# Projections cut into pieces, new stage orders, and upper parts multiplied first, in a four-stage graph network on one core

### What does this kernel compute?

```python
x = x + gcn0(relu(layernorm(x)), adj)   # 2 layers
x = x + att1(relu(layernorm(x)), adj)   # 12 heads, bias 2*adj
x = x + att2(relu(layernorm(x)), adj)   # 12 heads, bias adj
x = x + gcn3(relu(layernorm(x)), adj)   # 2 layers

# gcn0, one layer: three 384x384 projections of h
u = (h @ (h @ Wl.T).T) on and above the diagonal, (h @ (h @ Wr.T).T) below it
a = exp(u / sqrt(384)) * adj;  a = a / sum(a)
h = relu(layernorm(a @ (h @ Wlin.T + b)) * ln_a + ln_b)

# att: q, k, v, out projections, softmax over the 64 nodes of a graph
p = softmax(q @ k.T * 384 ** -0.5 + bias);  o = (p @ v) @ Wo.T + bo

# gcn3, one layer: three projections of h, for the parts above, on and below the diagonal
a = softmax(h @ h.T / sqrt(384)) * adj;  a = a / sum(a)
h = relu(layernorm(upper(a) @ hl + diag(a) * hs + lower(a) @ hr))
```

### Which lines change?

Projections are cut into pieces that are steps of their own: `ml`, `mr` and `k` into three (one per output block), `lin` and `w0`, `w1`, `w2` into two. Inside each product all terms with `t_hi` come first and those with `t_lo` last, and the wait for `t_lo` moves from ahead of the product to between them in `ml`, `mr`, `q` and `w0`; likewise `o_lo` in `out`, and the two halves of the swapped tokens in `w1`. In the attention stages VectorE's `soft` becomes three steps, `s`, `soft` and `abs`. All lists are replaced, also those between stages. The second and the last round are written out ahead of and behind the loop. GpSimd still multiplies all softmax weights by their factor, as before. The operations and their sizes stay as they were. Cut to its core:

```diff
--- before.py
+++ after.py
 GCN0_ORDERS = [
-    "aT_1.0' mr_1.1' hT_0.0 agg_1.0' u_1.1' lin_1.1' mr_0.0 aT_1.1' ml_0.0 hT_0.1 u_0.0 lin_0.0 aT_0.0 "
-    "agg_1.1' agg_0.0 ml_0.1 mr_0.1 hT_1.0 u_0.1 lin_0.1 aT_0.1 agg_0.1 ml_1.0 mr_1.0 hT_1.1 lin_1.0 "
-    "u_1.0 ml_1.1",
+    "aT_0.0' ml0_0.1' agg_0.0' ml1_0.1' mr0_0.1' ml2_0.1' mr1_0.1' mr2_0.1' hT_1.0' lin0_0.1' u_0.1' "
+    "lin1_0.1' mr0_1.0' ml0_1.0' aT_0.1' ml1_1.0' agg_0.1' ml2_1.0' mr1_1.0' mr2_1.0' lin0_1.0' hT_1.1' "
+    "u_1.0' lin1_1.0' ml0_1.1' ml1_1.1' mr0_1.1' mr1_1.1' aT_1.0' mr2_1.1' ml2_1.1' hT_0.0 agg_1.0' "
+    "u_1.1' lin0_1.1' ml0_0.0 ml1_0.0 mr0_0.0 ml2_0.0 mr1_0.0 mr2_0.0 lin1_1.1' aT_1.1' u_0.0 agg_1.1' "
+    "hT_0.1 lin0_0.0 lin1_0.0",
...
 ATT_ORDERS = [
-    "k.1' pt0.0' pt2.0' pt1.0' pv0.0' pv1.0' pv2.0' hT.0 scores.1' q.0 out.0' v.0 k.0 pt0.1' pt1.1' "
-    "pt2.1' pv0.1' pv1.1' pv2.1' hT.1 scores.0 q.1 out.1' v.1",
-    "exp.0' k.1' pt0.0' pt2.0' pt1.0' norm.0 pv.0' hT.0 q.0 exp.1' norm.1 k.0 pt0.1' pt1.1' pt2.1' pv.1' "
-    "hT.1 q.1",
-    "stat.0 pv.0' hT.0 soft.1' out.0' stat.1 fac.1' v.0 pv.1' hT.1 soft.0 out.1' fac.0 v.1",
-    "stat.0 xb.1' bias.1' stat.1 p.1' xb.0 bias.0 p.0",
+    "k1.1' pt0.0' k2.1' pv0.0' pt1.0' pt2.0' scores.1' pv1.0' pv2.0' hT.0 q.0 out.0' v.0 k0.0 k1.0 pt0.1' "
+    "k2.0 pt1.1' pt2.1' pv0.1' pv1.1' pv2.1' hT.1 scores.0 q.1 out.1' v.1 k0.1",
+    "norm.0 pv.0' hT.0 q.0 exp.1' norm.1 pt0.1' pt1.1' pt2.1' k.0 pv.1' hT.1 q.1 exp.0 pt0.0 k.1 pt1.0 "
+    "pt2.0",
+    "stat.0 v.1' s.1' pv.0' hT.0 soft.1' abs.1' stat.1 out.0' fac.1' v.0 pv.1' hT.1 s.0 soft.0 abs.0 "
+    "out.1' fac.0",
+    "xb.0' bias.1' p.0' stat.0 xb.1' stat.1 p.1' bias.0",
 ]
 GCN3_ORDERS = [
-    "hT_1.1' w2_1.0' u_1.1' aT_1.0' w0_1.1' hT_0.0 w1_1.1' u_0.0 agg_1.0' aT_1.1' w2_1.1' w0_0.0 hT_0.1 "
-    "w1_0.0 agg_1.1' aT_0.0 w2_0.0 u_0.1 agg_0.0 w0_0.1 w1_0.1 hT_1.0 aT_0.1 w2_0.1 u_1.0 agg_0.1 w0_1.0 "
-    "w1_1.0",
+    "w01_0.1' w10_0.1' hT_1.0' w11_0.1' w20_0.1' w21_0.1' w00_1.0' agg_0.1' u_1.0' w01_1.0' w10_1.0' "
+    "w11_1.0' hT_1.1' w20_1.0' w21_1.0' u_1.1' aT_1.0' w00_1.1' w01_1.1' hT_0.0 agg_1.0' u_0.0 aT_1.1' "
+    "w10_1.1' w11_1.1' w20_1.1' w00_0.0 w21_1.1' w01_0.0 w10_0.0 hT_0.1 w11_0.0 agg_1.1' aT_0.0 w20_0.0 "
+    "w21_0.0 u_0.1 agg_0.0 aT_0.1 w00_0.1",
...
@@ -180,8 +186,10 @@
     round_of(1)
     if meanwhile is not None:
         meanwhile()
-    with eng.Fori(2, ITER) as r:
+    round_of(2)
+    with eng.Fori(3, ITER - 1) as r:
         round_of(r)
+    round_of(ITER - 1)
 
 
 def run_between(line, ended, begun):
@@ -210,14 +218,17 @@
     return not isinstance(i, int) or i > 0
 
 
-def exact_product(nc, out, terms):
-
-
-
-    for k, (lhs_hi, lhs_lo, rhs_hi, rhs_lo) in enumerate(terms):
-        nc.tensor.matmul(out, lhs_hi, rhs_hi, start=(k == 0), stop=False)
-        nc.tensor.matmul(out, lhs_hi, rhs_lo, start=False, stop=False)
-        last = nc.tensor.matmul(out, lhs_lo, rhs_hi, start=False, stop=(k == len(terms) - 1))
+def exact_product(nc, out, terms, tokens_stay=False, tokens_lo_made=None):
+
+
+
+    pairs = [(w, t_hi) for w_hi, w_lo, t_hi, _ in terms for w in (w_hi, w_lo)]
+    pairs += [(w_hi, t_lo) for w_hi, _, _, t_lo in terms]
+    for k, (w, t) in enumerate(pairs):
+        if k == 2 * len(terms) and tokens_lo_made is not None:
+            tokens_lo_made()
+        last = nc.tensor.matmul(out, t if tokens_stay else w, w if tokens_stay else t,
+                                start=(k == 0), stop=(k == len(pairs) - 1))
     return last
...
-            def ml(s, i):
-                weights_made(pe, g, phase, 3 * l + LEFT, i)
-                pe.wait_ge(dve_done[s], DV[s](f"t_lo_{l}", i))
-                project_T(bufs[s], bufs[s].rows[l], LEFT).then_inc(pe_done[s], 1)
...
-            def lin(s, i):
-                b = bufs[s]
-                weights_made(pe, g, phase, 3 * l + LIN, i)
-                pe.wait_ge(act_done[s], AC[s](f"ml_{l}", i))
-                for t in range(T):
+            def project_T(s, i, out, m, o):
+                b = bufs[s]
+
+                def tokens_lo_made():
+                    pe.wait_ge(dve_done[s], DV[s](f"t_lo_{l}", i))
+                return exact_product(nc, out[:, o], [
+                    (g.w_hi[:, SLOTS[phase][3 * l + m], c, o * P:(o + 1) * P], g.w_lo[:, SLOTS[phase][3 * l + m], c, o * P:(o + 1) * P],
+                     b.t_hi[:, c], b.t_lo[:, c]) for c in range(C)],
+                    tokens_lo_made=tokens_lo_made if o == 0 else None)
+
+            def ml(o):
+                def stage(s, i):
+                    if o == 0:
+                        weights_made(pe, g, phase, 3 * l + LEFT, i)
+                        pe.wait_ge(dve_done[s], DV[s](f"t_hi_{l}", i))
+                    mm = project_T(s, i, bufs[s].rows[l], LEFT, o)
+                    if o == C - 1:
+                        mm.then_inc(pe_done[s], 1)
+                return stage
...
+            def lin(t):
+                def stage(s, i):
+                    b = bufs[s]
+                    if t == 0:
+                        weights_made(pe, g, phase, 3 * l + LIN, i)
+                        pe.wait_ge(act_done[s], AC[s](f"ml_{l}", i))
                     at = slice(t * P, (t + 1) * P)
                     mm = exact_product(nc, b.ps[:, 2 * l + t, 0:FEAT], [
-                        (b.t_hi[:, c, at], b.t_lo[:, c, at], g.w_hi[:, SLOTS[phase][3 * l + LIN], c], g.w_lo[:, SLOTS[phase][3 * l + LIN], c])
-                        for c in range(C)])
-                mm.then_inc(pe_done[s], 1)
+                        (g.w_hi[:, SLOTS[phase][3 * l + LIN], c], g.w_lo[:, SLOTS[phase][3 * l + LIN], c], b.t_hi[:, c, at], b.t_lo[:, c, at])
+                        for c in range(C)], tokens_stay=True)
+                    if t == T - 1:
+                        mm.then_inc(pe_done[s], 1)
+                return stage
...
-        def soft(s, i):
+        def scores(s, i):
             b = bufs[s]
             dve.wait_ge(pe_done[s], PE[s]("scores", i))
             dve.wait_ge(pool_done[s], PO[s]("bias", i))
@@ -964,11 +996,18 @@
                 b.ps[:, :, 0:C * P].rearrange("p r (c k) -> p r c k", c=C),
                 b.bias[:].rearrange("p t k -> p (t k)").unsqueeze(1).unsqueeze(1)
                 .broadcast_to([P, HPC, C, T * NODES]), ALU.add).then_inc(dve_done[s], 1)
+
+        def soft(s, i):
+            b = bufs[s]
             wait_own(s, "s", i)
             nc.vector.tensor_reduce(b.max[:], b.s_rows, AX.X, ALU.max).then_inc(dve_done[s], 1)
             wait_own(s, "max", i)
             nc.vector.tensor_tensor(b.e_rows, b.s_rows, b.max[:].unsqueeze(2).broadcast_to([P, HT, NODES]),
                                     ALU.subtract).then_inc(dve_done[s], 1)
+
+        def absolute(s, i):
+            b = bufs[s]
+            wait_own(s, "s", i)
             nc.vector.tensor_reduce(b.absmax[:], b.s_rows, AX.X, ALU.max, apply_absolute_value=True)\
                 .then_inc(dve_done[s], 1)
...
         def q(s, i):
-            pe.wait_ge(dve_done[s], DV[s].all(i, ("t_lo", 0), ("o_lo", 1)))
+            pe.wait_ge(act_done[s], AC[s]("t_hi", i))
+            if later(i):
+                pe.wait_ge(dve_done[s], DV[s]("o_lo", i - 1))
             if started(i, before_att):
                 pe.wait_ge(before.dve_done[s], before.DV[s]("o_lo", ITER - 1))
             weights_made(pe, g, phase, WQ, i)
-            project_T(bufs[s], bufs[s].ps_row, WQ).then_inc(pe_done[s], 1)
-
-        def k(s, i):
-            pe.wait_ge(dve_done[s], DV[s].all(i, ("t_lo", 0), ("xout", 1)))
-            if started(i, before_att):
-                pe.wait_ge(before.dve_done[s], before.DV[s]("xout", ITER - 1))
-            weights_made(pe, g, phase, WK, i)
-            project_T(bufs[s], bufs[s].ps_row2, WK).then_inc(pe_done[s], 1)
+
+            def tokens_lo_made():
+                pe.wait_ge(dve_done[s], DV[s]("t_lo", i))
+            project_T(bufs[s], bufs[s].ps_row, WQ, tokens_lo_made=tokens_lo_made).then_inc(pe_done[s], 1)
+
+        def k(c):
+            def stage(s, i):
+                if c == 0:
+                    pe.wait_ge(dve_done[s], DV[s].all(i, ("t_lo", 0), ("xout", 1)))
+                    if started(i, before_att):
+                        pe.wait_ge(before.dve_done[s], before.DV[s]("xout", ITER - 1))
+                    weights_made(pe, g, phase, WK, i)
+                mm = project_T(bufs[s], bufs[s].ps_row2, WK, chunks=(c,))
+                if c == C - 1:
+                    mm.then_inc(pe_done[s], 1)
+            return stage
...
-            pe.wait_ge(dve_done[s], DV[s].all(i, ("o_lo", 0), *([("t_lo", -1)] if more else [])))
+            pe.wait_ge(act_done[s], AC[s]("o_hi", i))
+            if more:
+                pe.wait_ge(dve_done[s], DV[s]("t_lo", i + 1))
             after = phases[phase + 1]
             if not more and after.attention:
                 pe.wait_ge(after.dve_done[s], after.DV[s]("t_lo", 0))
             weights_made(pe, g, phase, WO, i)
```

(162 more changed lines are left out.)

### What does the profiler show before the change?

How to read it: one execution, slowest core, us unless ns; L and a number is a source line. 1 busy time by engine, 2 the same in 40 slices (tenths; PEclk the granted TensorE clock), 3 DMA queues, 4 the chain that set the end, 5 groups by cost and what they waited for, 6 DMA issues and landing times.

```text
span 2964.6 us, 85207 instructions
## 1 busy us (share of the span) xinstructions
PE 2769.1 (93%) x34304; PEld 2538.4 (86%) x34304; DVE 2043.2 (69%) x3932; ACT 1210.9 (41%) x1941; POOL 1320.3 (45%) x2315
## 2 busy tenths in 40 slices
PE   6999999999998999999999999999899999999997
PEld 6888888888888888888888888888888888888886
DVE  4666666666677777777777777777667777777776
ACT  3333333333344333333333333343454544545453
POOL 1212122122224333333333333333388878888887
PEclk9999999999999999999999999999999999999999
DMA  4111111211112111111131111111111112111120
GB/s 147 41 59 58 58 58 39 66 51 58 58 51 76 44 46 46 46 43 44 47 95 47 44 43 46 46 44 58 49 44 53 53 35 71 35 53 53 37 69 32
DMA packets 116485, 158.86 MB, mean 54 GB/s; under 512 B 8000, under 2 KB 112320, under 8 KB 116416
## 3 DMA queue, kind: packets, MB, share of 16 engines
q1 hardware_dynamic: 116416, 157.88, 16.4%
HBM read 107.52 MB, written 50.33 MB: 53 GB/s over the span
## 4 chain that ended last, share of the span: by engine, by line
issue 42%; PE 31%; POOL 14%; DVE 8%; ACT 3%; DMA 1%; POOLq 0%; SPq 0%; ACTq 0%; DVEq 0%
PE ps L218 8%; PE ps L220 8%; PE ps L219 8%; POOL wide L860 4%; POOL wide L868 3%; PE ps L1541 3%; POOL x_rstd L835 1%; PE ps L1478 1%; DVE wide L1385 1%; POOL rstd L482 1%; PE ps L1519 1%; POOL small L473 1%; POOL bias L848 1%; ACT wide L549 1%; POOL x_rstd L458 1%
## 5 line engine op out<-in xcount | busy, mean ns | idle before, releaser
L218 PE MATMUL ps<-w_hi,split 128*128 128x384 f32 x2304 | 795.9, 345 | 5.8 <-DVE split L989 4.6
L220 PE MATMUL ps<-w_hi,split 128*128 128x384 f32 x2304 | 776.1, 337 | 0.0
L219 PE MATMUL ps<-w_lo,split 128*128 128x384 f32 x2304 | 775.8, 337 | 0.0
L218 PE MATMUL ps<-split,w_hi 128*128 128x256 f32 x2304 | 660.2, 287 | 46.3 <-DVE split L946 43.5
L220 PE MATMUL ps<-split,w_lo 128*128 128x256 f32 x2304 | 645.2, 280 | 0.0
L219 PE MATMUL ps<-split,w_hi 128*128 128x256 f32 x2304 | 645.1, 280 | 0.0
L218 PEld LDWEIGHTS ps<-split,w_hi 128*128 128x128 f32 x2304 | 434.9, 189 | 77.3 <-DVE split L946 52.6
L218 PEld LDWEIGHTS ps<-w_hi,split 128*128 128x128 f32 x2304 | 435.7, 189 | 33.0 <-issue 10.2
L220 PEld LDWEIGHTS ps<-split,w_lo 128*128 128x128 f32 x2304 | 437.3, 190 | 0.0
L219 PEld LDWEIGHTS ps<-split,w_hi 128*128 128x128 f32 x2304 | 435.4, 189 | 0.0
L219 PEld LDWEIGHTS ps<-w_lo,split 128*128 128x128 f32 x2304 | 434.1, 188 | 0.0
(11 more groups left out here) (131 smaller groups left out, 5002.3 us busy)
## 6 DMA issues: line engine op xcount, KB each, us to landing
x_after<-wide SPq DMA_DIRECT2D x96, 384.0 KB, 2.5
xin<-x_after SPq DMA_DIRECT2D x96, 384.0 KB, 3.3
xin<-in_x SPq DMA_DIRECT2D x32, 384.0 KB, 4.1
wide<-in_x SPq DMA_DIRECT2D x32, 384.0 KB, 3.6
wide<-x_after SPq DMA_DIRECT2D x32, 384.0 KB, 3.5
out<-wide SPq DMA_DIRECT2D x32, 384.0 KB, 2.7
w_raw<-in_w SPq DMA_DIRECT2D x4, 2304.0 KB, 12.3
adjin<-in_adj SPq DMA_DIRECT2D x32, 256.0 KB, 3.6
```

The source lines that it names most:

```text
L218: nc.tensor.matmul(out, lhs_hi, rhs_hi, start=(k == 0), stop=False)
L219: nc.tensor.matmul(out, lhs_hi, rhs_lo, start=False, stop=False)
L220: last = nc.tensor.matmul(out, lhs_lo, rhs_hi, start=False, stop=(k == len(terms) - 1))
```

### How long did it take before?

| | us |
|---|---|
| median of three runs | 2964.77 |
| the profiled execution, its own time | 2966.38 |
| its span | 2964.6 |
| TensorE busy (93%) | 2769.1 |
| VectorE busy (69%) | 2043.2 |
| GpSimd busy (45%) | 1320.3 |
| ScalarE busy (41%) | 1210.9 |

### Faster or slower?

The kernel now needs 2.7% less time.

The changed kernel took 2883.86 us (median of four runs, 2879.42 to 2888.40) against 2964.05 us of the kernel before on the same chip: a ratio of 0.9727, 95% interval 0.9714 to 0.9740, or 80 us less. The profiled execution has a span of 2879.0 us.

A forecast was written before the change was run, and what follows sets the result against it. The prediction took TensorE to bound the kernel, with only its waits to win: 22 us and 18 in attention, 18 in gcn0, 10 in gcn3, sum 68, less 10, giving 2907 us, with 2865 to 2955 us in 8 of 10 cases.

The forecast's parts named there:

- That TensorE sets the time and that only its waits can be won: Whole kernel: TensorE is busy 2713 of the four stages' 2892 us, its work stays, so only its waits can shrink.
- The step on q in attention: Attention, stream 1: six products needing only t_hi cover 0.7 of the 0.95 us subtraction, about 22 us in 32 groups.
- The step on stream 0: Attention, stream 0: q right behind hT loses at the rounding to t_hi what its early start gains; nothing counted.
- The feared 1.5 us in every group of both streams: Rival: q behind hT waits for both copies, 1.5 us in 64 attention groups, 96 us, near 2993 us; slower 0.12.
- the 40 us counted for attention in all: Attention: 22 us at q of stream 1, plus 18 of 36 us between the transposes and the pv products.
- The 10 us taken off in the forecast: Whole kernel: 10 us deducted for waits the new lists open and code fetched once more in written-out rounds.
- those of the graph stages: Aggregation waits: 18 of 24 us won in gcn0, with projection pieces put ahead, and 10 of 19 in gcn3.

### Why the time fell by 80 us, and what of the prediction held

The main cause: all four engines' lists were made anew together, with projections in pieces, and the products no longer wait for the lower parts of the tokens. TensorE, busy for 93% of the span, lost 75 of 178 us of waits while its work and pitch stayed the same; the other 11 us of the profiled span are busy time, for which no run shows a cause. Two runs divide it. With the new lists and pieces but the waits ahead of the products the kernel took 2946 us; with upper parts first but the old lists 2958 us; with both 2884. By stages: in the two graph stages the lists alone brought 49 of 61 us (gcn0 801.8 to 773.1, gcn3 800.5 to 780.2). In attention the lists alone cost 28 us and the upper parts alone brought 1; both together brought 24 (1206.7 to 1182.4). The rounds that are written out ahead of and behind the loop are not the main cause: between the third and the fifteenth round gcn0 already lost 30.3 of its 37.8 us (631.0 to 600.7).

That TensorE sets the time and that only its waits can be won: held. The forecast of 2907 us was 23 us too high, within its range.

The step on q in attention, that running six products under the subtraction wins 22 us in stream 1: the wait does go, but the term doesn't stand alone. With upper parts first and the old lists the wait vanished and a round of attention kept its 38.1 us, while the wait for the softmax weights grew from 17.0 to 46.5 us. So TensorE's wait at q was not what set the round; that a chain through the softmax of both streams set it is read from these waits and not shown by itself. In the new lists the scores of stream 1, moved ahead of stream 0's last pv products, are needed for the gain: with them alone put back attention took 36 us more, 12 more than before the change.

The step on stream 0, that q right behind hT wins and loses about the same: half right. It waits 34.0 us in 29 places, 1.2 us each, where q waited about 0.76 us; and it waits for the split of the attention output, not for that of the tokens. The feared 1.5 us in every group of both streams didn't come: in stream 1 the scores still stand ahead of q.

Of the 40 us counted for attention in all 24 came. The 26 rounds behind the starts of the two stages lost 31 us (38.1 to 36.9 us each), and the starts took 7 us back, where the scores now wait for v (13.2 us in two places). The 10 us taken off in the forecast were for such new waits and for code that is fetched once more; no run shows the code's share.

The terms that were mis-sized most are those of the graph stages: 18 us forecast in gcn0 and 10 in gcn3, 37.8 and 22.8 measured. The forecast priced one wait in each and took half to three quarters of it. In gcn0 all three kinds of waits went, 32 us between 8 and 805 us (23.0, 5.3 and 3.7), but for one of 3.5 us. On top of the lists, waiting for the upper parts alone gave 9 us of the gain. In gcn3 the wait shrank by 12.4 us (19.4 to 7.0), and TensorE's busy time by 7.3 us (775.0 to 767.7), which the forecast held fixed. That the sum came out only 23 us too high is partly luck: the graph stages were 33 us too low and attention 16 us too high, before the 10 us taken off.

That a delay in one list goes through the others was seen with upper parts first in the old lists. A third of a projection, 1.06 us, was put ahead of an aggregation of gcn0 that had no wait. VectorE's fixed list then stood up to 3.0 us for that result instead of 1.8, a round took 53.8 us instead of 52.6, and 55.2 to 55.4 where the clock fell as well; gcn0 took 31 us longer. The run doesn't show whether gcn0's wait for the copy of `lin`, which stands at a later aggregation, could be won by one move.

The Trainium skill, page "TensorE: Matmul & The Clock Gate", section "Architectural detail: the array is 16× 32×32, not 1× 128×128", says that the queues of ScalarE and VectorE are strictly first in, first out. The trace agrees: VectorE's waits for that result rose from 36.5 to 51.7 us between 100 and 750 us, with other work standing behind it.

Not settled: what the cutting is worth without the new order. With the pieces of each projection joined at the place of the first or of the last, the kernel was slower than before the change (3110 and 3057 us); the lists weren't made for whole projections, and whether better ones would make up for it is open. The written-out second and last rounds weren't tried apart.

### What carries over to other kernels?

Where every engine runs a fixed list, a wait of the busiest engine is not a price that its removal must win: here 43.5 us of waits went and the round stayed at 38.1 us. Before you add up such waits, ask which of them lie on a chain that closes through another stream; on such a chain only a step that shortens the chain counts. Before you move work ahead of a step, look in the timeline whether that step waits, since several steps can share a line, and whether another engine's list stands still for its result. Start the long path on the other engines first (here the scores), even where the busiest engine then waits a little more.

### What did the runs show of the hardware?

The granted clock of TensorE fell in rounds whose longest wait was 2.1 or 2.2 us. With the waits for the lower parts ahead of q, two rounds of the first attention stage had the same waits, 2.9 us in two places, the longer 2.1; in one of them the clock fell to its lower level (1.2 GHz) for a part, and it took 39.5 us at a mean of 0.96, the other 38.0 us at 1.00. In that round, by TensorE's timeline, the 2.1 us stood ahead of q, and inside q the distance of the 256-wide products went from 0.12 to 0.21 us:

```profile
1117.58 0.38 PE L228 MATMUL ps<-split,w_hi 128*128 128x256 f32 x1 [2.06 <-DVE split L976]
1118.98 0.28 PE L228 MATMUL ps<-split,w_hi 128*128 128x256 f32 x1
1119.10 0.38 PE L228 MATMUL ps<-split,w_lo 128*128 128x256 f32 x1
1120.77 0.41 PE L228 MATMUL ps<-split,w_hi 128*128 128x256 f32 x1
1120.98 0.41 PE L228 MATMUL ps<-split,w_lo 128*128 128x256 f32 x1
```

With a third of a projection moved in the old lists, a round of gcn0 with a wait of 2.2 us took 53.8 us at the full clock and 55.2 to 55.4 us with a fall. With pieces joined at the first place the clock stood at 0.95 in gcn0, between 100 and 750 us, where the changed kernel has 1.00. So a list that adds waits on TensorE can be paid twice. It need not be: with upper parts first in the old lists TensorE waited up to 2.5 us for the softmax weights, 46.5 us in all, and the clock between 900 and 1980 us read 1.00.

The Trainium skill, page "TensorE: Matmul & The Clock Gate", section "A second HAM failure mode: psum-queue depth-cycling", describes a kernel whose frequent small idle times between groups of matmuls let the clock go up and down. The trace agrees in that the clock went down and up between such waits, 0.96 and 1.00 in rounds of the same waits; the cycling through PSUM banks, which the page names with it, no run here tried.
